# Products without a reader in a wait of TensorE and between the banks of the position biases

### What is the reference?

```python
x = x + tanh(g_xattn[0]) * L0_xattn(layernorm(x), ctx, ctx, Wq, bq, Wk, bk, Wv, bv, Er)
# inside: scores = q @ k.T + skew(q @ Er.T); softmax; @ v   (16 heads of 8, 256 tokens)
...
```

### Which lines change?

While PE waits for the query stacks it multiplies the identity with the transposed context (128x512, f32) into the bank that held the keys of the second half: one product at once, one after each of POOL's six key parts, and one more. Nobody reads the results. After each of the 16 diag pairs it adds one such product of 128x128. The bank is taken out of ACT's ring for this stage, which then has three banks in place of four.

```diff
         if kind == ("att0", "body1"):
+            rings["a"] = [0, 1, 3]
             for c in range(16):
                 use("d", "diag", c, half=0), use("a", "diag", c, half=1)
...
                 if name == "att0" and part == "body1":
+                    spin = BANK[turns["att0", 1, "a", "k"].bank]
+                    pe.wait_ge(act_drained, turns["att0", 1, "a", "k"].drained)
+
+                    def busy():
+
+                        mm(spin, ident, CT[:, 0, :], start=True, stop=True)
+
+                    busy()
+                    for n in range(1, 7):
+                        pe.wait_ge(k_parts, n)
+                        busy()
+                    busy()
                     pe.wait_ge(ones_in, 32)
...
                     for c in range(16):
                         placed("diag", c, 8, S - 1, slice(0, 4))
+                        mm(spin[:, 0:P], ident, CT[:, 0, 0:P], start=True, stop=True)
                         if c % 2:
                             placed("off", c // 2, 16, P - 1, slice(1, 4, 2))
```

### Where does the old version spend its time?

How to read it: one execution, slowest core, us unless ns; L and a number is a source line. 1 busy time by engine, 2 the same in 40 slices (tenths; PEclk the granted TensorE clock), 3 DMA queues, 4 the chain that set the end, 5 groups by cost and what they waited for, 6 DMA issues and landing times.

```text
span 826.2 us, 12114 instructions
## 1 busy us (share of the span) xinstructions
PE 722.3 (87%) x4740; PEld 495.9 (60%) x4740; DVE 455.7 (55%) x1390; ACT 284.0 (34%) x510; POOL 65.5 (8%) x84
## 2 busy tenths in 40 slices
PE   4589998999576968679999988889999999999997
PEld 2587676566334533335656655565766867767776
DVE  5467676247586573556677566566544353353431
ACT  1357676431220341312221221326233343333422
POOL 3300010040330000011000000000000000000000
PEclk9659999899678975556999976559999999999999
DMA  4540030500000003000000203000002001100000
GB/s 118 128 101 2 1 121 26 204 1 0 0 1 0 1 0 153 0 1 0 1 1 23 54 2 77 1 2 1 0 2 79 24 1 29 75 1 1 1 13 13
DMA packets 11719, 26.01 MB, mean 31 GB/s; under 512 B 784, under 2 KB 10128, under 8 KB 10640
## 3 DMA queue, kind: packets, MB, share of 16 engines
q1 hardware_dynamic: 10848, 24.46, 9.3%
q10 hardware_dynamic: 816, 0.79, 0.4%
HBM read 18.32 MB, written 0.52 MB: 23 GB/s over the span
## 4 chain that ended last, share of the span: by engine, by line
PE 56%; DVE 11%; ACT 3%; POOL 2%; issue 2%; DVEq 0%; ACTq 0%
PE bank L840 56%; POOL W_scratch L630 1%; POOL RS L587 1%; DVE arena L1786 1%; DVE X L1405 0%; DVE hidden L1769 0%; ACT XT L665 0%; DVE st L1599 0%; DVE W_scratch L1909 0%; DVE W_scratch L1334 0%; DVE W_scratch L1882 0%; DVE W_scratch L1879 0%; DVE W_scratch L1337 0%; DVE arena L1909 0%; DVE W_scratch L1837 0%
## 5 line engine op out<-in xcount | busy, mean ns | idle before, releaser
L665 ACT ACTIVATE hidden<-bank,small 128x512 f32<-128x512 f32 x154 | 104.9, 687 | 151.6 <-PE bank L840 151.6
L840 PEld LDWEIGHTS bank<-arena,hidden 128*128 128x128 f32 x1024 | 118.7, 193 | 12.0 <-issue 12.0
L840 PE MATMUL bank<-arena 128*128 128x512 f32 x256 | 122.6, 614 | 0.1
L840 PE MATMUL bank<-arena,hidden 128*128 128x128 f32 x1024 | 118.6, 275 | 0.0
L840 PE MATMUL bank<-XT,W_scratch 128*128 128x512 f32 x200 | 104.7, 667 | 1.0 <-DVE W_scratch L1891 0.7
L1975 DVE SCALAR_TENSOR_TENSOR W_scratch<-bank,comb,W_scratch 128x128 f32<-128x128 f32 x128 | 36.0, 345 | 105.7 <-PE bank L840 105.7
L587 POOL TENSOR_TENSOR RS<-VE,mhalf 128x4 f32<-128x4 f32 (+2 forms) x25 | 29.6, 1184 | 684.3 <-DVE VE L1604 335.1
L840 PEld LDWEIGHTS bank<-W_scratch,hidden 128*128 128x128 f32 x560 | 69.6, 197 | 23.1 <-issue 22.9
L665 ACT ACTIVATE gated<-bank 128x512 f32<-128x512 f32 x62 | 36.4, 596 | 119.1 <-PE bank L840 119.0
L840 PE MATMUL bank<-W_scratch,hidden 128*128 128x128 f32 x560 | 70.3, 281 | 7.5 <-DVE hidden L1769 7.4
L840 PEld LDWEIGHTS bank<-arena 128*128 128x128 f32 x256 | 46.0, 194 | 43.3 <-issue 41.9
(11 more groups left out here) (230 smaller groups left out, 970.5 us busy)
## 6 DMA issues: line engine op xcount, KB each, us to landing
arena<-w_dram SPq DMA_DIRECT2D x4, 2048.0 KB, 7.9
W_scratch<-w_dram SPq DMA_DIRECT2D x1, 3072.0 KB, 10.1
W_scratch<-w_dram SPq DMA_DIRECT2D x1, 1536.0 KB, 6.7
k<-W_scratch SPq DMA_DIRECT2D x12, 128.0 KB
q<-W_scratch SPq DMA_DIRECT2D x12, 128.0 KB
W_scratch<-w_dram SPq DMA_DIRECT2D x1, 1344.0 KB, 9.6
small<-small_dram SPq DMA_DIRECT2D x1, 1312.5 KB, 14.0
q<-hidden SPq DMA_DIRECT2D x6, 128.0 KB
```

The costliest lines, as they stand in the source:

```text
L665: act.activation(dst, src, func, **kw).then_inc(act_drained, 1)
L840: return pe.matmul(dst, lhsT, rhs, start=start, stop=stop, is_transpose=turn or None, skip_group_check=True)
```

### What were the times without the change?

| | |
|---|---|
| time, median of 3 runs | 824.89 us (821.24 to 827.53) |
| the profiled execution's own time | 828.24 us |
| its span in the profile | 826.2 us |
| PE busy, share of the span | 722.3 us, 87% |
| DVE busy | 455.7 us, 55% |
| ACT busy | 284.0 us, 34% |
| mean granted clock of PE | 0.859 |

### What happened to the run time?

Change in run time: +1.4%.

The kernel became slower: 833.88 us (median of 6 runs, 831.52 to 839.75) against 823.57 us for the kernel before on the same chips; ratio 1.014, interval 1.0108 to 1.0172. The profiled execution took 839.75 us with a span of 837.7 us, 11.5 us above the 826.2 us of before.

The account below looks back on a forecast made before the run. PE at half clock was taken to bound the bias stage; at full clock DVE would. Saving 4.5 us there and 3.3 us at the score stage's start, together 7.8 us, gave 817 us, range 811 to 828.

Parts of the forecast that it names:

- The wait is filled at no cost: Before the query stacks land at 31.38 us: eight products, 6.4 us of work, done near 29.9 us, delay nothing.
- PE at half clock sets the pace: Bias stage, 24.2 us: PE 100% busy at 0.50 bounds it; full clock needs about half of 0.89 us a bank pair.
- The added product: After each diag pair in the bias stage: about 0.2 us at full clock, the sum staying a little under DVE's copy.
- The clock holds through the stage: Bias stage: clock stays full, as at PE busy 2.34 of 4 us elsewhere; DVE then bounds, 4.5 us saved; called the doubt.
- The score stage starts at full clock: Score stage's start, 55.59 to 64.65 us: about three rounds at half clock, against 1.90 us each at full; 3.3 us saved.
- The way to the other side: Bias stage: clock still falls, sixteen products of 0.4 to 0.5 us cost 7 us, 832 us; slower by over 1%: 0.13.

### Why was the prediction wrong?

Predicted were 817 us (811 to 828), 7.8 us faster; measured were 833.88 us against 823.57, 10.3 us slower. The main cause: the sixteen 128x128 products between the banks stand in PE's own chain in a stage that PE bounds, and what they were counted on to keep up, the clock, does not set the pace of that stage. With the sixteen products alone, and the wait left empty, the kernel took 834.97 us and the bias stage 35.72 us; with the wait filled and no products between the banks it took 824.23 us against 824.43 for the kernel before, and the stage 24.21 us, as before to the hundredth.

- **The wait is filled at no cost: right, its size in part by luck.** The eight products were done near 30.75 us and the query stacks landed at 32.09 us. The clock was 1.00 through the wait, where it had fallen to half before. The 0.80 us a product was misread, though: the four records of 3.21 us behind it are two products of two records, 1.6 us each. In the wait the eight took 7.64 us, 0.86 us each where none waited, so the 6.4 us that were counted came out nearly right.
- **"PE at half clock sets the pace" of the biases: the step that failed.** That PE was 100% busy at a granted 0.50 was read as a stage that full clock would halve, from 0.89 us a pair of banks to about 0.45. But a pair of banks took 0.99 us at 1.00 and 0.98 us at 0.50, and with only the wait filled the first copies came 1.76 us apart at either clock. What sets the pace is how the moving operand is read: for one query position the 64 columns are four runs of 16 heads, and the heads lie 512 bf16 apart, 1,024 bytes. When the same products read neighbouring columns, 64 of them took 1.03 us at full clock instead of 16 in 1.05, and even at half clock the pairs came every 0.60 us, bounded by DVE. The Trainium skill's page "SBUF — State Buffer", section "Door 1: The DMA port swizzle", says that SBUF has lines of 16 bytes and that each access that crosses to a new line pays a penalty; this is the direction that the runs show, nearly four times at full clock, though no run tells the size of the line or separates the distance from the shape of the pattern.
- **The added product: mis-sized.** I counted 0.2 us at full clock, hidden under DVE's copy. It took 0.41 and 0.42 us in the two cases at full clock (33.08 to 33.49 us is one) and 0.73 us in the fourteen at half (36.80 to 37.53 us is one): 2 x 0.42 + 14 x 0.73 = 11.1 us. By estimate each also stops the overlap of one pair of banks with the next: a pair took 0.98 us up to the added product where pairs had come 0.89 us apart, 16 x 0.09 = 1.4 us. Against that, an idle 1.41 us of PE within the stage shrank to 0.32. Together 11.4 us, of 11.5 measured.
- **The clock holds through the stage: wrong.** It fell from 1.00 to 0.50 at 35 us, within 3 us. The argument was a stretch late in the kernel where it had held with PE busy 2.34 of 4 us; those were other products, and here the clock fell with PE shown busy 1.00 of 1 us before and after. Products four times as wide between the banks (853.29 us) did not hold it either. The Trainium skill's page "TensorE: Matmul & The Clock Gate", section "What's actually happening", says that activity releases the throttle. This case differs in so far as a PE shown busy on both sides of the fall lost the clock and, idle for 1.15 us in all, did not get it back for 41 us.
- **The score stage starts at full clock, 3.3 us: not had.** With the change the clock was back at 76 us, 8 us after the score stage began at 67.78; in the kernel before it was still 0.50 at 63 us and 0.78 from 64 to 65 us, 9 us after that stage's begin at 55.59.
- **The way to the other side was named, and it happened.** It stood at 832 us: the clock falls and sixteen products of 0.4 to 0.5 us cost 7 us. The size was short, at 0.73 us each, and the case had been given a chance of 0.13. A price paid on PE's chain in any case was set against a gain that hung on two things, the clock holding and the clock mattering, neither of which a row showed for these products.

One wait in the stage was not reckoned with. In the kernel before PE idles 1.41 us after 435 of the 512 bias products, with no releaser named. With neighbouring columns and an empty wait it came to the same place at 42.37 us in place of 50.14 and then idled 7.61 us, and the whole was 3.6 us shorter (819.93 us against 823.49). A full clock that did speed up these products might have met the same wait; this was not tested.

What stays open: how long the bias stage would take if the clock did hold to its end, since no kernel kept it there; what PE waits for at that place; and why, with neighbouring columns and the wait filled, one execution took 812.63 us and ten others 820.45 to 825.42, no less than the kernel before on the whole.

### What carries over to other kernels?

An engine that is 100% busy at half clock isn't thereby bounded by its clock. Before paying for a warm PE, look for the same instruction at both clocks (here the first microseconds after a filled wait would have told it), and look at the stride of its moving operand: here 64 columns from heads 1,024 bytes apart took 61 ns (0.98 us / 16) at either clock, and 16 ns at full clock when they lay side by side. Work without a reader cost nothing that could be measured in a wait, and had its full price between instructions of the bounding engine.

### What did the runs show of the hardware that was not expected?

- The granted clock fell in the middle of unbroken PE activity: from 0.99 to 0.50 at 35 us with PE shown busy 1.00 of 1 us on both sides.
- Mixed with the strided bias products, dense 128x512 products that took more than half of PE's time (2.0 us of each 3.0 to 3.9 us round) left the mean clock of the stage at 0.52.
- A 128x512 f32 product between the banks took 2.0 us at half clock from its start to what follows, where in the wait at full clock the next followed after 0.86 us (two weight loads a product, 0.43 us apart): more than twice.
- The granted clock alone does not give the pace early in the kernel: at 17.39 us, in a stretch that shows 1.00, two products of that size took 3.21 us, 1.6 us each.
- A bank filled faster moves the wait elsewhere: with the bias products at 25 ns each (7.89 us / 310, while DVE copied without a break) PE idled 7.61 us with no releaser named, while the DMA queues were busy (share 1.05 from 44 to 48 us; 1.00 in the kernel before, where PE worked on). In the four traces with nothing between the banks the idle time comes at the same place of PE's program, after 435 records of its products counted from the last projection, and lasts 1.00 to 7.61 us. What is waited for there is not shown.
